# Expert slots written out, the rank matmuls one step later, the first expert step in attention step 41

**Trace summary.** One profiled execution on the slowest core, in us unless ns is written; L12 is line 12 of the kernel. 1 busy time (PEld: TensorE's weight loads), 2 busy tenths in 40 slices (PEclk: granted clock), 3 DMA queues, 4 the chain that ended last, 5 costly groups with the idle time before them and its releaser, 6 DMA issues.

```text
span 837.3 us, 26846 instructions
## 1 busy us (share of the span) xinstructions
PE 759.6 (91%) x8148; PEld 697.3 (83%) x8149; DVE 718.5 (86%) x2548; ACT 647.8 (77%) x1424; POOL 587.9 (70%) x660
## 2 busy tenths in 40 slices
PE   3689999999679899999999999699999999999992
PEld 3679999999558798888887788589989899898992
DVE  5889999999868978879799888799888898888881
ACT  1768999999776676777766775589989899898991
POOL 2749999999600452765765777777777777777774
PEclk9799999999889999999999999799999999999997
DMA  8997988886221441333332235333333323333210
GB/s 344 420 361 272 324 311 321 317 313 250 83 70 39 139 115 51 116 100 97 113 92 73 81 94 131 89 107 105 85 93 92 91 75 89 89 89 86 71 46 4
DMA packets 71659, 122.21 MB, mean 146 GB/s; under 512 B 11890, under 2 KB 59467, under 8 KB 68744
## 3 DMA queue, kind: packets, MB, share of 16 engines
q1 hardware_dynamic: 59144, 98.09, 35.2%
q0 software_dynamic: 12416, 22.87, 8.4%
HBM read 85.86 MB, written 36.12 MB: 146 GB/s over the span
## 4 chain that ended last, share of the span: by engine, by line
PE 46%; DVE 16%; issue 5%; POOL 4%; ACT 1%; DVEq 0%; POOLq 0%; ACTq 0%
POOL out L1712 4%; PE bank L1859 4%; PE bank L1880 4%; PE bank L1861 4%; PE bank L1879 4%; PE bank L1860 4%; PE bank L1881 4%; DVE attn_payload L1100 3%; PE bank L1371 3%; PE bank L1374 2%; PE bank L1847 2%; PE bank L1396 2%; DVE attn_qk_lo L1038 2%; DVE attn_bn_stats L1111 1%; PE bank L1383 1%
## 5 line engine op out<-in xcount | busy, mean ns | idle before, releaser
L936 POOL DMA_INDIRECT rows_by_expert<-attn_payload,attn_row_index x171 | 184.3, 1078 | 145.3 <-DVE attn_row_index L1243 95.6
L1712 POOL DMA_INDIRECT out<-hnT x184 | 215.5, 1171 | 56.1 <-issue 46.3
L1743 ACT ACTIVATE hnT<-bank,b_sb 128x256 f32<-128x256 f32 x368 | 144.2, 483 | 1.0 <-DVE hnT L1795 0.6
L693 PE MATMUL bank<-tok_scaled_weights,tok_x_row 128*128 128x128 f32 x1192 | 140.6, 275 | 0.3 <-ACT tok_scaled_weights L363 0.3
L693 PEld LDWEIGHTS bank<-tok_scaled_weights,tok_x_row 128*128 128x128 f32 x1192 | 138.9, 192 | 1.7 <-DVE tok_scaled_weights L607 0.6
L1795 DVE TENSOR_TENSOR hnT<-hnT 128x1024 f16<-128x1024 f32 x92 | 112.7, 1224 | 19.4 <-ACT hnT L1752 16.7
L1879 PE MATMUL bank<-w_hi,hnT 128*128 x736 | 129.2, 219 | 0.0
L1881 PE MATMUL bank<-w_hi,hnT 128*128 x736 | 128.9, 219 | 0.0
L1880 PE MATMUL bank<-w_lo,hnT 128*128 x736 | 128.8, 219 | 0.0
L451 POOL TENSOR_SCALAR tok_scaled_weights<-tok_w,tok_gamma 128x128 f32<-128x128 f32 x169 | 114.8, 691 | 13.4 <-PE bank L678 9.5
L363 ACT ACTIVATE tok_scaled_weights<-tok_w,tok_gamma 128x128 f32<-128x128 f32 x358 | 113.5, 395 | 2.9 <-PE bank L693 2.8
(11 more groups left out here) (236 smaller groups left out, 2185.1 us busy)
## 6 DMA issues: line engine op xcount, KB each, us to landing
tok_x_row<-x_tiles SPq DMA_DIRECT2D x11, 3328.0 KB, 12.3
hnT<-rows_by_expert SPq DMA_DIRECT2D x92, 132.0 KB, 2.2
h_rows<-tok_h_row SPq DMA_DIRECT2D x13, 832.0 KB, 12.5
hnT<-x_img SPq DMA_DIRECT2D x7, 1352.0 KB, 17.1
attn_h_in<-h_rows SPq DMA_DIRECT2D x42, 192.0 KB
attn_w_ffn_f<-w SPq DMA_DIRECT2D x8, 512.0 KB, 4.7
tok_x_row<-x_tiles SPq DMA_DIRECT2D x2, 1536.0 KB, 31.4
out<-hnT POOLq DMA_INDIRECT x184
```

The source lines that it names most:

```text
L693: last = nc.tensor.matmul(o, tile(t, k), wg[:, t % 4, k, :], start=False, stop=k == TILES_IN - 1 and i == n - 1)
L936: nc.gpsimd.indirect_dma_start(out=kept.by_expert[:, :], out_offset=bass.IndirectOffsetOnAxis(ap=idx[0:rows, b % 4, TILES * j + k:TILES * ...
L1712: nc.gpsimd.indirect_dma_start(out=self.out[:, :], out_offset=bass.IndirectOffsetOnAxis(ap=pay[:, j % SLOT_UNROLL, k, D + 3:D + 4].bitcast ...
L1743: last = nc.scalar.activation(g[:, j % 2, c, :], up_ps[j % 2][c // 2][:, c % 2 * SLOT:(c % 2 + 1) * SLOT], ACT.Gelu, bias=kept.b1[:, bass. ...
```

**Starting point.**

| | before |
|---|---|
| median of 3 runs | 839.35 us (837.48 to 841.55) |
| profiled execution | 839.65 us, span 837.3 us |
| TensorE busy | 759.6 us, 91% |
| TensorE weight load busy | 697.3 us, 83% |
| VectorE busy | 718.5 us, 86% |
| ScalarE busy | 647.8 us, 77% |
| GpSimd busy | 587.9 us, 70% |
| granted TensorE clock, mean | 0.973 |

**Task.**

```python
h = tok(x, gamma, beta, W, b)                    # 128 images x 169 tokens x 128
h = h + attn(layernorm(h), Wq, Wv, Wk)           # sigmoid q, k, v; masked softmax
# the expert layer:
xt = layernorm(h).reshape(-1, 128)
probs = softmax(xt @ Ws + bs); prob_max = max(probs); routes = argmax(probs)
y = [gelu(xt @ W1[e] + b1[e]) @ W2[e] + b2[e] for e in range(8)]   # 128 -> 512 -> 128
h = h + (y of the token's own expert) * prob_max
```

**Patch.** The expert steps from the fifth on are written out for TensorE, VectorE, ScalarE and GpSimd in place of the loop, and TensorE loads a packed word of expert numbers at every eighth slot. The loads on the queue of SyncE keep their loop. `ranks` moves from the end of the step three behind a batch's last to the next step, behind `attend`; `read_ranks` moves behind `qk_low` of that step. The first expert step goes with attention step 41.

```diff
@@ -825,7 +825,7 @@
         STEPS = TRIPLES + 4
         COUNT_AT = sum(BATCH_SIZES[:EARLY_BATCH + 1]) + 4
         COLUMNS_AT, ROW_AT, TABLE_AT, SHARES_AT = COUNT_AT + 1, COUNT_AT + 2, COUNT_AT + 3, COUNT_AT + 6
-        EXPERTS_AT = TRIPLES
+        EXPERTS_AT = TRIPLES - 2
         LAST_RUN = kept.run[len(BATCHES) % 2][0:SLOTS, :]
         W_FIRST, W_EVERY = 7, 4
 
@@ -1017,7 +1017,7 @@
                         exp_logits(b)
                     if n >= EXPERTS_AT:
                         experts.peeled(experts_step, n - EXPERTS_AT)
-                experts.rest(act, experts_step, STEPS - EXPERTS_AT)
+                experts.rest_unrolled(experts_step, STEPS - EXPERTS_AT)
 
             @block.vector
             def _(dve):
@@ -1251,8 +1251,6 @@
                     placing, choosing, rooting = (batch_ending(n - lag) for lag in (4, 3, 2))
                     if n == TABLE_AT:
                         plan.early_table(dve)
-                    if placing is not None:
-                        read_ranks(placing)
                     if choosing is not None and placing is None:
                         read_logits(choosing)
                     if n == 0:
@@ -1260,6 +1258,8 @@
                         more_inits()
                     if n < TRIPLES:
                         qk_low(n)
+                    if placing is not None:
+                        read_ranks(placing)
                     if 0 <= n - 1 < TRIPLES:
                         add_attended(n - 1)
                     if choosing is not None:
@@ -1294,7 +1294,7 @@
                         plan.early_words(dve)
                     if n >= EXPERTS_AT:
                         experts.peeled(experts_step, n - EXPERTS_AT)
-                experts.rest(dve, experts_step, STEPS - EXPERTS_AT)
+                experts.rest_unrolled(experts_step, STEPS - EXPERTS_AT)
 
             @block.tensor
             def _(pe):
@@ -1412,13 +1412,15 @@
                                                 stop=k == tiles - 1)
                     last.then_inc(s_rk, 1)
 
-                experts_step, load_words = experts.tensor(pe, s_rk_read)
+                experts_step = experts.tensor(pe, s_rk_read)
                 queries_keys(0)
                 for n in range(STEPS):
                     if n < TRIPLES:
                         values(n)
                     if 0 <= n - 1 < TRIPLES:
                         attend(n - 1)
+                    if (b := batch_ending(n - 4)) is not None:
+                        ranks(b)
                     if n + 1 < TRIPLES:
                         queries_keys(n + 1)
                     if 0 <= n - 2 < TRIPLES:
@@ -1433,13 +1435,11 @@
                         scores(n)
                     if 0 <= n - 1 < TRIPLES:
                         transposes(n - 1)
-                    if (b := batch_ending(n - 3)) is not None:
-                        ranks(b)
                     if n == ROW_AT:
                         plan.early_row_of_columns(pe)
                     if n >= EXPERTS_AT:
                         experts.peeled(experts_step, n - EXPERTS_AT)
-                experts.rest(pe, experts_step, STEPS - EXPERTS_AT, load_words)
+                experts.rest_unrolled(experts_step, STEPS - EXPERTS_AT)
 
 
 class Plan:
@@ -1617,7 +1617,6 @@
 
 
     LAST = 4
-    PEEL = 28
     COUNT, JUMPS, COLUMNS, ROW, WORDS_AT = 6, 7, 8, 9, 10
 
     def __init__(self, nc, kept, hnT, table, ffn, plan, out):
@@ -1656,17 +1655,10 @@
     def peeled(self, step, n):
         step(0, n, lambda lag: n >= lag)
 
-    def rest(self, eng, step, first, round_begins=lambda i: None):
-
-        for n in range(first, self.PEEL):
-            self.peeled(step, n)
-        loops = (SLOTS - self.PEEL) // SLOT_UNROLL
-        with eng.Fori(0, loops) as i:
-            round_begins(i)
-            for j in range(self.PEEL, self.PEEL + SLOT_UNROLL):
-                step(i, j, lambda lag: True)
-        for n in range(self.PEEL + SLOT_UNROLL * loops, SLOTS + self.LAST):
-            step(loops, n - SLOT_UNROLL * loops, lambda lag, n=n: n - lag < SLOTS)
+    def rest_unrolled(self, step, first):
+
+        for n in range(first, SLOTS + self.LAST):
+            step(0, n, lambda lag, n=n: lag <= n < SLOTS + lag)
 
     def stores(self, i, j):
 
@@ -1715,7 +1707,7 @@
                     in_=o[:, j % OUT_RING, k, :], in_offset=None,
                     bounds_check=last_row, oob_is_err=False).then_inc(s_st[j % OUT_RING], 16)
 
-        self.rest(pool, lambda i, j, live: live(4) and store(i, j - 4), 0)
+        self.rest_unrolled(lambda i, j, live: live(4) and store(i, j - 4), 0)
         for s in range(SLOTS - OUT_RING, SLOTS):
             pool.wait_ge(s_st[s % OUT_RING], 32 * self.stores(0, s))
 
@@ -1809,24 +1801,23 @@
             last.then_inc(s_o, 1)
 
         def step(i, j, live):
-            peeled = isinstance(i, int) and i == 0
             if live(0):
                 normalise(i, j)
             if live(1):
                 low(i, j - 1)
-            if peeled and j == self.COUNT:
+            if j == self.COUNT:
                 plan.count(dve, last_run)
-            if peeled and j == self.JUMPS:
+            if j == self.JUMPS:
                 plan.jumps(dve)
-            if peeled and j == self.COLUMNS:
+            if j == self.COLUMNS:
                 plan.later_columns(dve)
             if live(3):
                 gelu_low(i, j - 3)
-            if peeled and j == self.ROW:
+            if j == self.ROW:
                 plan.later_table(dve)
             if live(4):
                 finish(i, j - 4)
-            if peeled and j == self.WORDS_AT:
+            if j == self.WORDS_AT:
                 plan.words(dve)
 
         return step
@@ -1881,54 +1872,40 @@
                     last = nc.tensor.matmul(o[:, k, :], glo, whi, start=False, stop=k == 1 and c == FC - 1)
             last.then_inc(s_down, 1)
 
-        words, straight = [None, None], {}
-
-        def load_word(at, digits):
-            return pe.value_load(table[0:1, 2, bass.ds(at, 1)], min_val=0, max_val=EXPERTS ** digits - 1)
-
-        def load_words(i):
-
-            for half in range(2):
-                words[half] = load_word(SLOT_UNROLL * i + self.PEEL - self.LAST + 8 * half - EARLY_SLOTS, RUN)
-
-        def load_straight(s):
-
-            if s in (0, SHORT):
+        words = {}
+
+        def load_word(s):
+
+            if s < EARLY_SLOTS:
                 if s == 0:
                     pe.wait_ge(plan.s_early_words, 1)
-                straight[s] = load_word(WORDS + s, SHORT)
-            elif s in (EARLY_SLOTS, EARLY_SLOTS + 8, SLOTS - RUN):
+                at, digits = WORDS + s, SHORT
+            else:
                 if s == EARLY_SLOTS:
                     pe.wait_ge(plan.s_words, 1)
-                straight[s] = load_word(s - EARLY_SLOTS, RUN)
-
-        def expert_of(i, j):
-            if isinstance(i, int):
-                s = SLOT_UNROLL * i + j
-                first = max(at for at in straight if at <= s)
-                return (straight[first] >> 3 * (s - first)) & (EXPERTS - 1)
-            half, k = divmod(j - self.PEEL + self.LAST, 8)
-            if half == 2 or half == 1 and k < 2:
-                half, k = half - 1, k + 8
-            return (words[half] >> 3 * k) & (EXPERTS - 1)
+                s = min(s, SLOTS - RUN)
+                at, digits = s - EARLY_SLOTS, RUN
+            words[s] = pe.value_load(table[0:1, 2, bass.ds(at, 1)], min_val=0, max_val=EXPERTS ** digits - 1)
+
+        def expert_of(s):
+            first = max(at for at in words if at <= s)
+            return (words[first] >> 3 * (s - first)) & (EXPERTS - 1)
 
         def step(i, j, live):
-            peeled = isinstance(i, int) and i == 0
             if live(1):
-                if peeled and j == self.ROW + 1:
+                if j == self.ROW + 1:
                     pe.wait_ge(plan.s_later, 1)
                 transposes(i, j - 1)
-            if isinstance(i, int):
-                s = SLOT_UNROLL * i + j
-                load_straight(s - 2 if s < SLOTS else SLOTS - RUN if s == SLOTS else None)
             if live(2):
-                up(i, j - 2, expert_of(i, j - 2))
-            if peeled and j == self.ROW:
+                if (j - 2) % SHORT == 0:
+                    load_word(j - 2)
+                up(i, j - 2, expert_of(j - 2))
+            if j == self.ROW:
                 plan.later_row_of_columns(pe)
             if live(4):
-                down(i, j - 4, expert_of(i, j - 4))
-
-        return step, load_words
+                down(i, j - 4, expert_of(j - 4))
+
+        return step
 
 
 def build(nc, out, **a):
```

**Effect.** About level: a run takes 0.42% less time than it did.

The changed kernel takes 836.6 us (835.26 to 838.0) beside 839.66 us (837.48 to 842.55), 19 runs each: a ratio of 0.9958, 95% interval 0.9952 to 0.9965, or 3.06 us less. Its profiled execution has a span of 834.8 us in place of 837.3.

A forecast was written before the change was run, and what follows sets the result against it. GpSimd's scatters and stores were taken to set the end, so mainly an earlier batch 6 could move it: 3.5 + 0.5 + 1.2 - 0.5 = 4.7 us less, giving 834.7 us, range 830.5 to 839.5.

The forecast's parts named there:

- GpSimd, not TensorE, sets the end: From 459.67 us on GpSimd is busy almost without a break, so time saved on TensorE mostly lengthens the queue ahead of it.
- batch 6, awaited by GpSimd, would be placed 3.5 us earlier: At batches 0 to 6: about 5.5 us of TensorE's stand before the ranks goes, read_ranks holds up VectorE; 3.5 us gained.
- 0.5 us of slack at batch 7: In GpSimd's scatters at batch 7: some 0.5 us of slack adds to the gain.
- the stores would gain 1.2 us: At the end: VectorE and TensorE done some three slots earlier, GpSimd runs those at 2.55 in place of 2.97; 1.2 us.
- the two early expert steps would cost 0.5 us at batch 9: At batch 9: the expert steps put ahead delay its placing, where GpSimd has under 2 us of slack; minus 0.5 us.
- The feared way to no gain: At batch 10: expert steps inside 41 to 45 place it late, GpSimd stands 5 to 6 us; ends at 840.5 us.

**Why the prediction was right, and where its sum was off.**

The main cause of the outcome: GpSimd's queue of indirect DMAs (71 scatters, which write the last five batches' rows sorted by expert, then 184 stores of the result) sets the end of both kernels, so a change that lets VectorE finish its last slot 11.45 us earlier (822.31 to 810.86 us) takes only 3.06 us off the time (839.66 to 836.6 us). With one of the two stores of each slot left out of both kernels, the same change took off 11.03 us (836.66 to 825.63 us; 10.5 us by the ratios to the kernel before, as the two ran in different sessions). 834.7 us had been forecast, in a range of 830.5 to 839.5, with a gain of over 0.5% a little likelier than not; the gain was 0.42%.

- **That GpSimd, not TensorE, sets the end.** Right. Writing out the expert slots alone, without the rest of the change, brought VectorE's last slot forward by 5.86 us and left the time at 839.5 us, ratio 0.9994 (0.9981 to 1.0006).
- **That batch 6, awaited by GpSimd, would be placed 3.5 us earlier.** Right in kind, too large: its first scatter started 2.60 us earlier, 457.07 in place of 459.67 us. From 270 us to there TensorE's stand of 5.0 us ahead of the rank matmuls went, but 2.4 us of new waits came, 1.0 for ScalarE's exp_scores and 1.4 for VectorE's reading of the ranks.
- **That 0.5 us of slack at batch 7 would go.** Right: GpSimd's wait of 0.77 us there became the usual gap of 0.30.
- **What the sum left out: the same 71 scatters became slower.** The stretch from batch 6's first scatter to the first store took 97.87 us before, 97.40 without that slack, and 99.02 after: 1.62 us lost. With the ranks moved alone it was 100.43 us, and the first store started no earlier than before (558.08 in place of 557.54 us, in an execution 1.4 us over that kernel's median). The timeline shows how: a VectorE instruction with both inputs in SBUF holds up a scatter that starts beside it; read_ranks no longer stands between two of these (x_lo and qk_lo), and one scatter that lasted 1.31 us lasts 2.64. Others moved too: one of 1.84 us became one of 2.43. In all, the scatters' time over 0.97 us each grew from 6.85 to 8.45 us, 1.60 of the 1.62 lost; that read_ranks is what lengthened them wasn't tried by itself.
- **That the stores would gain 1.2 us, some slots being stored at 2.55 us in place of 2.97 once VectorE is done.** Right: from the first store to the end of the last 271.24 us became 270.13, 1.11 us less. The last seven slots were stored at 2.55 us each, in the kernel before three of the last five. The 2.97 (2.99 without the loop's turns) was taken as given; it is VectorE that sets it, whose subtraction of 1.23 us holds every second store until 0.84 us behind its end. The store that starts at 821.43 us in the kernel before is the 179th, not the 178th as the forecast has it; the 2.97 us a slot is right.
- **That the two early expert steps would cost 0.5 us at batch 9.** Not seen: GpSimd waits at no batch behind 6. The feared way to no gain, a late last batch, was half there: ScalarE loaded three tables and the last row numbers were ready at 537.67 in place of 535.43 us, but GpSimd, feared to stand there from about 537 us on, reached them only at 541.25 us. With the first expert step put back to attention step 43 the changed kernel took 836.93 us, so that part gives and costs nothing measurable in the time.

The sum as measured in the profiles: 2.60 + 0.47 - 1.62 + 1.11 = 2.56 us, which is the whole distance between the two last stores; 4.7 us had been forecast, and the feared 0.5 us that never came hid a part of the miss. The step that failed in size is the gain at batch 6 net of the scatters behind it: 3.5 us forecast, 2.60 - 1.62 = 0.98 us measured.

One thing stays open: moving the ranks alone (839.0 us) and writing out the slots alone (839.5 us) add up to about 1 us, the two together without the early expert steps took 836.93 us. In the profiles most of the difference lies in the stores: from the first to the end of the last they took 1.05 us less than before with the slots alone, 0.05 us more with the ranks alone, and 2.06 us less with both. Why is not shown, and the intervals of the three, 0.1 to 0.2% to each side, cover much of it.

**What to carry to other kernels.**

An engine at 70% busy can be the one that sets the end: if, up to its last instruction, the idle time ahead of each never exceeds the same short gap, its queue is full, and what speeds up the engines ahead of it mostly lengthens the queue. Then count that engine's own stretch, from its last real wait to its end, and ask what sets the length of its instructions. Here that would be worth over four times the change: with 0.8 us less of one VectorE subtraction a slot, the time fell by 13.75 us. That kernel left out three quarters of the low part of the GELU's output and its result is not usable; a way to keep the result and free the stores was not tried.

**What the runs showed of the hardware.**

- An indirect DMA of GpSimd takes 0.97 us with 0.30 us behind it, but in the changed kernel those that started while VectorE ran the subtraction of 1.23 us, with both inputs in SBUF, and at least 0.1 us before its end, ended 0.83 to 0.89 us behind it: a store took 1.39 us where it started 0.68 us into it. A scatter that started at the head of three such instructions in a row (x_lo and two of qk_lo) took 2.64 us and ended 0.85 us behind the last. Not each such row holds one: a scatter that started 0.46 us into the two of qk_lo (505.54 us) took 1.08 us and ended 0.25 us behind them. Beside an instruction with an input from a PSUM bank it stayed at 0.99 us.
- That makes GpSimd run at VectorE's pace while it is far behind: 2.99 us a slot at a constant distance of 13.6 us (from the end of VectorE's slot to the first store of it), over some 75 slots of the changed kernel, with 2.55 us of work of its own. With the subtraction cut to 0.43 us the slot took 2.56 us.
